# One order of all steps replaced by another in an eight-core vision-transformer kernel

## The edit

The text that drives the merge is replaced as a whole. The steps, their instructions and the rules for banks are the same; each engine meets its instructions in another order, and banks and work slots are dealt out anew along it.

```diff
 MERGE = """
-Q2 S R A2 Q A S A Q A3 S R E2 Q R A3 S E3 S Q E A E S3 E R A I2 Q A2 S R I E2 R I R Q I2 A2 M A R2 A2 M A B A2 B A2 R B2
-A2 B E A2 E2 I B E B3 E2 A4 M A2 I2 E I E A E2 F E2 I F E2 F A F E2 F E2 A2 F A M3 I A I A2 F I F M I2 F A2 M3 A I2 A S
-E A E2 I2 J I2 M J I2 A E J2 I D I J2 I D I J D3 M J2 A E2 M3 I A2 E I2 M I A D A I2 C2 M2 E M D M N C E D M2 N M2 E N I
-A N M D M N2 M D M N E D A D I A N A2 N A M4 I E2 C3 I M E A4 E3 C3 I E2 A3 I M I A I E M H3 M H4 E A2 H E2 M A E3 H G
-H3 A E2 G E3 G A3 I3 G2 E R E3 I A2 G3 A G I2 E A E2 L2 A2 E A3 L2 E A2 E A I L3 E2 I2 L2 I3 A L2 K2 L A3 K I3 A I2 A8 M
-E M K3 M3 A2 I M3 I3 M A K2 E A K E M2 A3 E2 P E A3 P2 E3 P E2 P M E P2 E3 P2 M I3 M I M2 P M P O I2 O2 P M2 I M3 E2 I E
-O2 E O M2 I E M2 E2 O E O E I O M E I2 M3 E3 M2 E5 I2 M2 E3 I2 M I M3 E I3 M E I M I3 M4 I4 M10
+Q S R A2 Q A Q S A4 Q S E2 S R3 A3 E A Q E3 A2 E S Q R I2 A E2 I E A5 S I B A3 E3 Q B3 I S A I A M A2 S B A2 I2 R B M E
+S B3 I2 E2 A E3 A3 I3 E A2 F2 E Q E2 A F A E F E A E F E2 A R A R M F2 A I F2 A I E A I E2 I2 E A3 I A I R E M E M J2 M
+I J I2 E2 I M D2 J3 D M I D A M2 A I D I A E2 M3 I J A J A D A M2 A J E D2 C M I4 M2 A C M D M N M D M C N M D M N2 A D
+E I2 E N A3 I N E A C3 M R M2 E3 M N A N2 A3 M3 I C I C2 I M A3 E I2 A E H2 E H2 A2 H E M2 A H A E S H E H2 E H E2 H E H3 I M
+A I G E2 G E A E2 G A M I2 G3 A E I E M2 E2 A G A G R G I3 E3 A3 M L2 A E L A L E A2 L2 I E A L A L E M I L I E2 I2 L A
+I A2 M A M E K3 I2 A I2 A2 L2 A3 I E A3 M3 A6 K I K A E K I3 A K E2 K2 M A2 M I4 E P2 E2 I E2 P2 E2 M P2 M I E2 P2 I M2
+I2 M2 P E M P E I O E O2 E M3 E M E2 I P2 E I E2 M E7 O M E2 M O E O M2 I2 O3 E2 M4 I2 M2 I2 M2 I M E M I2 M I2 M I M2
+I4 M14
 """
```

More of the change, by code:

```diff
@@ L311 @@
 MERGE = """
-Q2 S R A2 Q A S A Q A3 S R E2 Q R A3 S E3 S Q E A E S3 E R A I2 Q A2 S R I E2 R I R Q I2 A2 M A R2 A2 M A B A2 B A2 R B2
-A2 B E A2 E2 I B E B3 E2 A4 M A2 I2 E I E A E2 F E2 I F E2 F A F E2 F E2 A2 F A M3 I A I A2 F I F M I2 F A2 M3 A I2 A S
-E A E2 I2 J I2 M J I2 A E J2 I D I J2 I D I J D3 M J2 A E2 M3 I A2 E I2 M I A D A I2 C2 M2 E M D M N C E D M2 N M2 E N I
-A N M D M N2 M D M N E D A D I A N A2 N A M4 I E2 C3 I M E A4 E3 C3 I E2 A3 I M I A I E M H3 M H4 E A2 H E2 M A E3 H G
-H3 A E2 G E3 G A3 I3 G2 E R E3 I A2 G3 A G I2 E A E2 L2 A2 E A3 L2 E A2 E A I L3 E2 I2 L2 I3 A L2 K2 L A3 K I3 A I2 A8 M
-E M K3 M3 A2 I M3 I3 M A K2 E A K E M2 A3 E2 P E A3 P2 E3 P E2 P M E P2 E3 P2 M I3 M I M2 P M P O I2 O2 P M2 I M3 E2 I E
-O2 E O M2 I E M2 E2 O E O E I O M E I2 M3 E3 M2 E5 I2 M2 E3 I2 M I M3 E I3 M E I M I3 M4 I4 M10
+Q S R A2 Q A Q S A4 Q S E2 S R3 A3 E A Q E3 A2 E S Q R I2 A E2 I E A5 S I B A3 E3 Q B3 I S A I A M A2 S B A2 I2 R B M E
+S B3 I2 E2 A E3 A3 I3 E A2 F2 E Q E2 A F A E F E A E F E2 A R A R M F2 A I F2 A I E A I E2 I2 E A3 I A I R E M E M J2 M
+I J I2 E2 I M D2 J3 D M I D A M2 A I D I A E2 M3 I J A J A D A M2 A J E D2 C M I4 M2 A C M D M N M D M C N M D M N2 A D
+E I2 E N A3 I N E A C3 M R M2 E3 M N A N2 A3 M3 I C I C2 I M A3 E I2 A E H2 E H2 A2 H E M2 A H A E S H E H E2 H E H3 I M
+A I G E2 G E A E2 G A M I2 G3 A E I E M2 E2 A G A G R G I3 E3 A3 M L2 A E L A L E A2 L2 I E A L A L E M I L I E2 I2 L A
+I A2 M A M E K3 I2 A I2 A2 L2 A3 I E A3 M3 A6 K I K A E K I3 A K E2 K2 M A2 M I4 E P2 E2 I E2 P2 E2 M P2 M I E2 P2 I M2
+I2 M2 P E M P E I O E O2 E M3 E M E2 I P2 E I E2 M E7 O M E2 M O E O M2 I2 O3 E2 M4 I2 M2 I2 M2 I M E M I2 M I2 M I M2
+I4 M14
 """
```

## What the kernel has to compute

```python
tokens = einsum('npd,hd->nph', p, W) + b ; h = concat([cls, tokens]) + pos_embed   # (64, 197, 192)
qk = q * SCALE @ k.T                                     # 12 heads of 16
attn = relu(1 + qk + qk * qk / 2); attn = attn / attn.sum(-1)
h = h + (attn @ v) @ w_proj + b_proj                     # of layernorm(h)
a = softmax(q @ k.T * scale); x = x + branches((a @ v) @ w_proj + b_proj)
m = gelu(x * cmask @ w1 + b1) @ w2 + b2; x = x + branches(m * cmask)      # 192 -> 768 -> 192
```

## The kernel as it stood

| | |
|---|---|
| median of 3 runs | 304.66 us (304.54 to 305.76) |
| profiled execution | span 303.8 us, slowest of 8 cores (296.0 to 303.8) |
| TensorE (PE) busy | 278.1 us, 92% |
| TensorE weight loads (PEld) | 217.0 us |
| ScalarE (ACT) busy | 191.2 us, 63% |
| VectorE (DVE) busy | 179.9 us, 59% |
| GpSimd (POOL) busy | 58.9 us, 19% |
| chain that ended last | PE 63%, DMA 11%, SyncE's issues 9%, DVE 7%, ACT 5% |

### Profiler output for the unedited kernel

One profiled execution on the slowest core, in us unless ns is written; L12 is line 12 of the kernel. 1 busy time (PEld: TensorE's weight loads), 2 busy tenths in 40 slices (PEclk: granted clock), 3 DMA queues, 4 the chain that ended last, 5 costly groups with the idle time before them and its releaser, 6 DMA issues.

```text
span 303.8 us, 7388 instructions; the slowest of 8 cores (296.0 to 303.8 us)
## 1 busy us (share of the span) xinstructions
PE 278.1 (92%) x2884; PEld 217.0 (71%) x2884; DVE 179.9 (59%) x439; ACT 191.2 (63%) x324; POOL 58.9 (19%) x50
## 2 busy tenths in 40 slices
PE   2889999999999989989499989897999999999995
PEld 2779996787787877778376678655758776875752
DVE  5146595765764967766867257961597675592000
ACT  1003438768798659988044988589886867847421
POOL 8012310101920002745000300036120001203000
PEclk9999999999999999999956999999898799999999
DMA  6384986270278273005500081000181000000111
GB/s 173 114 248 116 261 225 214 51 193 2 59 192 226 89 162 82 4 3 112 130 1 4 5 199 42 2 3 0 24 217 45 2 1 5 2 2 0 42 42 40
DMA packets 10649, 25.33 MB, mean 83 GB/s; under 512 B 2864, under 2 KB 4728, under 8 KB 10616
## 3 DMA queue, kind: packets, MB, share of 16 engines
q1 hardware_dynamic: 10616, 24.87, 30.7%
HBM read 8.95 MB, written 1.22 MB: 33 GB/s over the span
## 4 chain that ended last, share of the span: by engine, by line
PE 63%; DMA 11%; SPq 9%; DVE 7%; ACT 5%; issue 4%; ACTq 0%
PE psum L621 40%; SPq L739 8%; PE psum L753 6%; PE psum L646 5%; DMA k_st_b<-qk_hi_b 4%; DMA img<-in_x 4%; PE psum L847 3%; PE psum L757 3%; PE psum L788 2%; DVE neg_max L1105 2%; DMA bias_fc<-in_b_fc 2%; PE psum L643 2%; PE psum L852 2%; PE psum L859 1%; ACT probs L947 1%
## 5 line engine op out<-in xcount | busy, mean ns | idle before, releaser
L947 ACT ACTIVATE probs<-psum 99x792 f32<-99x792 f32 x96 | 73.5, 829 | 21.8 <-PE psum L621 21.5
L1105 DVE TENSOR_REDUCE neg_max<-psum 99x4 f32<-99x788 f32 x48 | 45.0, 974 | 11.1 <-PE psum L621 10.8
L621 PE MATMUL psum<-w_tok,img 128*99 128x192 f32 x192 | 36.8, 350 | 8.1 <-DMA img<-in_x 8.1
L995 POOL TENSOR_TENSOR rstd_b<-ve_b,neg_half 99x8 f32<-99x8 f32 (+1 forms) x8 | 10.8, 1349 | 156.4 <-DVE ve_b L1073 156.4
L621 PEld LDWEIGHTS psum<-w_tok,img 128*99 128x99 f32 x192 | 33.2, 180 | 9.8 <-DMA img<-in_x 9.0
L967 ACT ACTIVATE hid<-psum,bias_fc 128x396 f32<-128x396 f32 x48 | 26.9, 589 | 18.5 <-PE psum L621 11.9
L621 PE MATMUL psum<-k_st_b,q_st_b 63*99 63x198 f32 x192 | 18.5, 302 | 6.2 <-DMA k_st_b<-qk_hi_b 5.2
L912 ACT ACTIVATE xn<-h,shift_a,rstd_a 99x192 f32<-99x192 f32 x16 | 7.5, 537 | 24.8 <-DVE shift_a L1080 24.8
L621 PEld LDWEIGHTS psum<-k_st_b,q_st_b 63*99 63x99 f32 x192 | 13.0, 187 | 12.8 <-issue 10.4
L621 PE MATMUL psum<-probs,vt_a 99*32 99x198 f32 (+1 forms) x384 | 20.7, 336 | 0.2 <-ACT probs L947 0.2
L753 PE MATMUL psum<-hid,w_fc 128*32 128x396 f32 x192 | 20.8, 504 | 0.0
(11 more groups left out here) (123 smaller groups left out, 506.3 us busy)
## 6 DMA issues: line engine op xcount, KB each, us to landing
img<-in_x SPq DMA_DIRECT2D x16, 297.0 KB, 4.5
q_st_a<-qk_hi_a SPq DMA_DIRECT2D x16, 148.5 KB, 2.9
k_st_a<-qk_hi_a SPq DMA_DIRECT2D x16, 148.5 KB, 3.1
q_st_b<-qk_hi_b SPq DMA_DIRECT2D x16, 148.5 KB, 2.9
k_st_b<-qk_hi_b SPq DMA_DIRECT2D x16, 148.5 KB, 3.1
q_st_a<-qk_lo_a SPq DMA_DIRECT2D x8, 148.5 KB, 3.2
k_st_a<-qk_lo_a SPq DMA_DIRECT2D x8, 148.5 KB, 3.0
q_st_b<-qk_lo_b SPq DMA_DIRECT2D x8, 148.5 KB, 3.1
```

The costliest lines, as they stand in the source:

```text
L621: return nc.tensor.matmul(dst, lhs, rhs, start=first, stop=last)
L947: nc.scalar.activation(probs[0:T, 2 * (w % 2) + n % 2, :, :], psum[0:T, t:t + 2, 0:TP], func, bias=bias)\
L995: nc.gpsimd.tensor_tensor(rstd[k][:, first:2, :], ve[k][:, first:2, :], neg_half[:, 4 * first:8].rearrange("p (a b) -> p a b", b=4), ALU.p ...
L1105: nc.vector.tensor_reduce(dst, src, AX.X, ALU.max, negate=True).then_inc(sem[f"bank_read{t}"], 1)
```

## A guess before measuring

The prediction took TensorE to bound the kernel, busy for 278.1 of 303.8 us. It summed 304.7 + 4.5 (less cover) + 1.5 (loads at the start) - 3.5 (better mixing) = 307 us, range 298 to 315.

## On the chip

The kernel now needs 3.5% less time.

The new order takes 295.11 us (median of 4 runs, 294.47 to 298.42) against 305.21 us for the old one on the same chip: ratio 0.965, 95% interval 0.958 to 0.973. The forecast was 307 us.

What follows compares the result with a forecast made beforehand.

Steps and rivals of the forecast that it cites:

- the step that failed: First maxima of pairs 1 to 3: 3 to 6 us less cover each, 1.5 us new wait a pair, 4.5 us together.
- The start: At the kernel's start: two loads (304 KB) go ahead of the second image, for which TensorE already waits, adding 1.5 us.
- set-up spread out later: At 20 to 40 us: helps VectorE but brings little, as TensorE was busy 20.00 of 20 us; no size given.
- Better mixing: Between 160 and 220 us, where TensorE was idle for about 5 us: saves 3.5 us.
- The way to the other side: Pair 1: earlier copies, covered sixth maximum remove 5 us idle and about 6 us half clock, about 297 us; faster 0.36.

## Afterwards

### Why the prediction was wrong

**The main cause.** The order got faster because, in the middle of the kernel, TensorE waits less: of 305.2 us, 10.1 us went; between steps 264 and 479 of 549 TensorE's empty time (its idle time ahead of each step) fell from 9.7 to 2.6 us in the median core. Waits for the stacked keys gave 3.0 us of this (3.5 to 0.5 us) and the steps around pair 3's products 2.8 us (2.8 to 0.0 us). A large part hangs on where the query and key products of pairs 1 and 3 (layer b) stand. The new order issues them before the last four scores of the pair ahead, with other work behind. With only these and two transposes put back into places like the old ones (8 steps of 549), the kernel took 302.6 us instead of 295.1 us, and the empty time rose from 12.6 to 17.8 us.

**Cover counted from the wrong point: the step that failed.** The prediction counted the steps between the SyncE step that issues the stack's twelve copies and the first maximum, found eleven to four, 13 to 9 and 14 to 8, and added 4.5 us of wait. The counts are right. (Seven, four and six steps of 0.8 to 1.1 us are 3.2 to 7.7 us, though, not 3 to 6.) But that step is SyncE's and empty for TensorE, and where it stands in the list says little of when the copies start. In the kernel they wait for two steps of TensorE: the pair's third query and key product, and the last score of the pair ahead, which still reads the stacked tiles. Counted on TensorE's own list from the later of these two to the first maximum, the cover is 12 and 12 steps in pair 1, 10 and 12 in pair 2, and 7 and 12 in pair 3. It grew or held where the prediction had it shrink. Counted from the product alone it would be 12 to 19, 16 to 15 and 10 to 22 steps, which doesn't fit pair 2, whose wait fell too.

In pair 1 the later of the two changed. TensorE and SyncE of the slowest core before, where it is the product:

```profile
134.74 2.98 PE L621 MATMUL psum<-xT,w_in_b 128*128 128x396 f32 x15 [0.24 <-ACT probs L947]
...
139.07 1.15 SPq L739 DMA_DIRECT2D q_st_b<-qk_hi_b  x2
...
145.47 0.80 PE L621 MATMUL psum<-k_st_b,q_st_b 63*99 63x198 f32 x12 [1.05 <-DMA k_st_b<-qk_hi_b]
```

And of the slowest core after, where it is the score:

```profile
133.31 0.81 PE L622 MATMUL psum<-q_st_b,k_st_b 64*99 64x198 f32 x12
...
134.20 1.15 SPq L740 DMA_DIRECT2D q_st_b<-qk_hi_b  x2
...
141.88 0.61 PE L622 MATMUL psum<-k_st_b,q_st_b 63*99 63x198 f32 x8 [0.83 <-DMA k_st_b<-qk_hi_b]
```

The product's result still has to pass ScalarE and VectorE, so the first copy is issued 1.3 us after its end; after the score it is issued within 0.1 us. TensorE's idle time within the maxima, for whatever cause, fell from 2.6, 1.4 and 0.7 us in pairs 1, 2 and 3 to 0.2, 0.1 and 0.0 us in the median core. So the term was not only mis-sized but had the wrong sign: the waits for the stacked keys fell by 3.0 us, where 4.5 us more were forecast.

The chain has a length that can be read: where pair 1's first maximum waited and the product was its last input, it began 7.6 to 8.0 us after that product's end, in the median core 7.7 to 7.8 us (old order, the old start with the new rest from step 264, and the new order with products put back). With 7 steps between them TensorE stood for 3.1 us, with 12 for 1.0 to 1.3 us, and with 15 (the old order with the first maxima put later) not at all at this maximum.

**The neighbours of these products.** In the old order pair 3's products stand between score steps 8 and 9 of pair 2. ScalarE and TensorE of the kernel before, slowest core (start us, us; in brackets empty time and what ended it):

```profile
211.81 4.49 PE L621 MATMUL psum<-xT,w_in_b 128*128 128x396 f32 x15 [1.30 <-ACT xT L901]
212.09 1.28 ACT L947 ACT_TABLE_LOAD   x1
213.38 0.83 ACT L947 ACTIVATE probs<-psum 99x792 f32<-99x792 f32 x1
214.11 0.58 ACT L926 ACTIVATE qk_hi_b<-psum,q_scale 128x396 fp32r<-128x396 f32 x1
...
216.83 2.26 ACT L947 ACTIVATE probs<-psum 99x792 f32<-99x792 f32 x3
...
217.71 0.43 PE L621 MATMUL psum<-q_st_b,k_st_b 64*99 64x198 f32 x4 [0.64 <-ACT probs L947]
```

And the same products in the kernel after:

```profile
204.12 2.98 PE L622 MATMUL psum<-xT,w_in_b 128*128 128x396 f32 x15
204.68 1.51 ACT L968 ACTIVATE hid<-psum,bias_fc 128x396 f32<-128x396 f32 x3
206.10 1.64 ACT L927 ACTIVATE qk_hi_b<-psum,q_scale 128x396 fp32r<-128x396 f32 x3
...
206.94 1.80 PE L647 MATMUL psum<-xT,w_fc 96*128 96x396 f32 x9
...
209.66 1.28 ACT L948 ACT_TABLE_LOAD   x1 [0.29 <-PE psum L622]
```

Before, the products wait 1.30 us for their transposed input, ScalarE comes to their first high half only behind a table load and an exponential, and the next scores wait for ScalarE. (The 4.49 us for the same 15 matmuls also hold a stretch at the half clock.) After, TensorE doesn't wait: nine matmuls of the MLP follow, and the table load comes when the products are drained. The load takes 1.28 us; the Trainium skill, ScalarE: Activation LUTs, section What ACT_TABLE_LOAD costs, has about 1283 ns for it and 1380 ns of draining beside. The trace agrees with the first; here the exponential begins at 213.38, right behind the load, and the ACTIVATE ahead of it ended at 212.06, so no drain is seen on either side.

**The start.** The prediction added 1.5 us for two loads put ahead of the second image. TensorE's wait for images did not grow: in the median core it was 7.2 us and is 7.3 us (in the slowest cores 8.1 and 6.5 us; it varies between cores by more than that). In the profiled runs the new order was 2.9 us behind at step 120 and level at step 260. Part of the 2.9 us belongs to that run, as the same steps took 2.3 us less to step 120 with the old rest behind step 264. That set-up spread out later brings little was right: that kernel took 305.6 us.

**Better mixing.** It was put at 3.5 us between 160 and 220 us. The direction was right and the term too small: from step 314 to 479 alone the empty time fell from 6.0 to 0.5 us. That includes the waits at the first maxima of pairs 2 and 3 (0.5 and 0.7 us before), which the prediction had put on the other side of its sum.

**The way to the other side.** The prediction named it, with 297 us: the copies start earlier, the maxima are covered, and the idle time goes. The idle time went, at 295.1 us, but the clock did not come back with it: the loss by the clock was 6.6 us before and 7.1 us after in the median core, 2.0 us of the latter in stretches at 0.81 in the first 45 us. Behind step 264 it fell only from 6.6 to 5.1 us, as the half-clock stretch that began at about 150 us in most cores now begins at about 175 us. That 297 us came close is partly luck: its own terms, 5 us of idle time and 6 us of clock off 304.7 us, give 294 us, of the clock's 6 us only 1.5 us came, and the idle time went in pairs 2 and 3 as well. The measured time also lies outside the range of 298 to 315 us.

**What stays open.** Putting the products of pairs 1 and 3 back costs most of the gain, so their place is needed for it; it doesn't make the gain alone. The new order up to step 264, pair 1's products included, with the old rest took 305.6 us. Two chains started earlier in the old order made it 317.4 us, though there pair 3's normalisation was moved as well and more than half of the loss is clock. Pairs 1 and 3 were put back together only, and how much of the rest belongs to each of the other moved steps was not isolated. Nor is it shown why the half-clock stretch moved to 175 us. Old start and new rest never gave the full 10 us (299.7 us at best), since each splice made waits at its own cut, 3.1 and 1.1 us in that one; behind step 280 it ran as fast as the new order, 138.5 against 140.0 us, the old one taking 148.5 us.

### What to carry to other kernels

When one list drives several engines, count the work that covers a latency on the engine that would wait, from the last of its own steps that the chain waits for to its own first consumer; there can be more than one such step, as here a product and the last reader of the tiles that are overwritten. A step that another engine executes says little of it. Measure the chain once (here 7.7 us from the product) and keep that much of the waiting engine's work in between, with the producers away from bursts that load the engine that drains them. Putting only the consumer later, or only the producer earlier, can move the wait or make a longer one: 303.8 and 317.4 us here, against 295.1 us for the whole order.

### What the runs showed that was not expected

- The slowest core is set in part by the clock. In the kernel with products put back the cores spanned 287.9 to 299.5 us with mean granted clocks from 0.993 to 0.969, though all run the same program on like data. The median span told the two kernels with the old start to step 237 and 264 apart (294.2 and 296.2 us) where the slowest core's time did not (301.7 and 301.1 us).
- TensorE waited 3.1 us for the stacked keys of layer a at the cut at step 123, though the two lists had placed the same steps there but for two query and key products of that layer. That these two make the wait was not tried by themselves.
- The granted clock had a third value. In the profile of the new order four cores, all of one die, show 0.81 for 6.3 to 7.9 us at about 18 and again at about 37 us, besides 1.00 and 0.50. The twelve matmuls of one embedding step took 2.62 us there and 2.11 us at 1.00.
